# A two-layer transformer kernel: per-unit normalisation of the attention output through DRAM, and a reordered last layer

## The diff under test

OT keeps two units in place of 16. After each unit the sync engine copies numerators to NUM and the denominators, compactly, to DC (`collect`). VectorE takes the reciprocals of a pair of units (`inverse`), they go to a DRAM tensor and come back spread over the rows of each head (`publish`), and GpSimd multiplies and splits the product in two halves EHO and ELO (`halves`), already in the layout of the output product's left operand. The last unit takes another way, by TensorE (`choose`, `spread`). The output products of tiles 0 to 3, which use only the first eight units, and the steps behind them are put between the last steps of attention (`between`), where the scores use four PSUM banks in place of three. In the last layer the normalised x is transposed once and kept in float32, the logits are one product in place of three split ones, the routing weights stay unnormalised and their sum is divided out at the end, and the input scales are made directly in transposed layout. ScalarE makes the normalised x of tiles 4 to 7 (VectorE of tiles 0 to 3). The order of every engine's end is written out by hand.

```diff
+        LAST_STEPS = (UNITS - 2, 6)
+        INV = nc.dram_tensor("inv", (2, 2 * REP, DIM), F32, kind="Internal").ap()
+
...
+        LAST_TURN = key_turn(*LAST_STEPS, 0)
+        KEY_BANK = [KEYBANKS[n % 3] if n < LAST_TURN else (KEYBANKS + (2,))[(n - LAST_TURN) % 4]
+                    for n in range(len(KEY_ORDER))]
+
...
+            def collect(u, slot, pair, turn):
+
+                sp.wait_ge(sem("ot_done"), u + 1)
+                sp.wait_ge(sem("norm_done"), pair + 1)
+                for b in range(REP):
+                    rows = slice(64 * slot + HD * b, 64 * slot + HD * b + HD)
+                    sp.dma_start(NUM[rows, turn], OT[32 * b:32 * b + HD, slot]).then_inc(sem(f"on_loaded{slot}"), 16)
+                rows = slice(64 * slot, 64 * slot + 64)
+                sp.dma_start(DC[rows, turn], OT[HD::32, slot]).then_inc(sem(f"on_loaded{slot}"), 16)
+
+            def publish(pair, turn, heads=2 * REP):
+
+                sp.wait_ge(sem("inverted"), pair + 1)
+                back = INV[turn, 0:heads]
+                sp.dma_start(back.rearrange("h (m c) -> (h m) c", c=32), RC[0:heads * HD, turn]).then_inc(
+                    sem("inv_stored"), 16)
+                sp.wait_ge(sem("inv_stored"), 16 * pair + 16)
+                sp.dma_start(DEN[0:heads * HD, turn], back.rearrange("h (o c) -> h o c", o=1).broadcast_to(
+                    [heads, HD, DIM])).then_inc(sem("inv_loaded" if pair < PAIRS - 1 else "last_inv_loaded"), 16)
 
...
+            for U in range(1, UNITS - 3):
+                collect(U - 1, (U - 1) % 2, (U - 1) // 2, ((U - 1) // 2 + 1) % 2)
+                if U % 2 == 0:
+                    publish(U // 2 - 1, U // 2 % 2)
+                ahead(U, (U + 1) // 2 + 1, U % RING, True)
+            collect(UNITS - 4, 0, PAIRS - 2, 1)
             ahead(UNITS - 3, PAIRS - 1, (UNITS - 3) % RING, False)
+            collect(UNITS - 3, 1, PAIRS - 2, 1)
+            publish(PAIRS - 2, 1)
             ahead(UNITS - 2, PAIRS - 1, (UNITS - 2) % RING, False)
+            collect(UNITS - 2, 0, PAIRS - 1, 0)
+            publish(PAIRS - 1, 0, REP)
...
+            def halves(pair, rows, turn, name, n):
+
+                pool.tensor_tensor(ONF[rows], NUM[rows, turn], DEN[rows, turn], ALU.mult).then_inc(sem(name), 1)
+                pool.wait_ge(sem(name), n + 1)
+                pool.tensor_copy(EHO[rows, pair], ONF[rows]).then_inc(sem(name), 1)
+                pool.wait_ge(sem(name), n + 2)
+                pool.tensor_tensor(ELO[rows, pair], ONF[rows], f32(EHO[rows, pair]), ALU.subtract).then_inc(sem(name), 1)
+                pool.wait_ge(sem(name), n + 3)
+
+            def halves_pair(pair, turn):
+
+                pool.wait_ge(sem("inv_loaded"), pair * 16 + 16)
+                halves(pair, slice(0, P), turn, "half_step", pair * 3)
+                pool.sem_inc(sem("norm_done"), 1)
 
...
+            def norm4(t):
+                rstd(slice(t, t + 1), 3 + 2 * TT + t)
+                if t >= QT:
+                    pool.wait_ge(sem("rstd_done"), 3 + 2 * TT + t)
+                    pool.tensor_scalar(NMR[:, t:t + 1], MV[:, t, 0:1], RSTD[:, t:t + 1], -1.0, ALU.mult,
+                                       ALU.mult).then_inc(sem("nmr_done"), 1)
+
+            def add_biasf(t):
+                pool.wait_ge(sem("tail_loaded"), 16 * 3)
+                pool.wait_ge(sem(parted("xe", t)), t % QT + 1)
+                pool.tensor_tensor(X[:, t], X[:, t], BIASF[:], ALU.add).then_inc(sem("biasf_done"), 1)
+
...
+            norm4(0)
+            halves_pair(PAIRS - 2, 1)
+            norm4(1)
+            add_biasf(0)
+            norm4(2)
+            pool.wait_ge(sem("last_inv_loaded"), 16)
+            halves(PAIRS - 1, slice(0, P // 2), 0, "norm_half", 0)
+            norm4(3)
+            low_z(0)
+            low_z(1)
+            add_biasf(1)
...
+            def columns_x(t):
+                act.wait_ge(sem("te_done"), t + 1)
+                if t >= 4:
+                    act.wait_ge(sem("zi_done"), t - 3)
+                act.activation(EF[:, t % 4], PS[:, 4].rearrange("p (k t) -> p k t", k=KT), ACT.Copy).then_inc(
+                    sem("ef_done"), 1)
+
...
+            def normal_x(t):
+                act.wait_ge(sem("nmr_done"), t - QT + 1)
+                act.wait_ge(sem("te_done"), t - 1)
+                src = X[:, t].rearrange("p (C c h j) -> p C h c j", C=2, c=2, h=2)
+                dst = XE[:, t % 2].rearrange("p (C h c j) -> p C h c j", C=2, c=2, h=2)
+                for C in range(2):
+                    act.activation(dst[:, C], src[:, C], ACT.Identity, bias=NMR[:, t:t + 1],
+                                   scale=RSTD[:, t:t + 1]).then_inc(sem(parted("xe", t)) if C else sem("xe_half"), 1)
 
...
+            def inverse(pair, rows, turn):
+
+                dve.wait_ge(sem("on_loaded0"), (pair + 1) * ON_SEM)
+                if rows.stop == P:
+                    dve.wait_ge(sem("on_loaded1"), (pair + 1) * ON_SEM)
+                dve.reciprocal(RC[rows, turn], DC[rows, turn]).then_inc(sem("inverted"), 1)
+
...
+                    if s == 4 and pair is not None:
+                        inverse(pair, slice(0, P), turn)
...
+            def scaled(t):
+                dve.wait_ge(sem("o_done"), t + 1)
+                dve.tensor_tensor(EYS[:, t % 2], PS[:, out_bank(t)], SOB[:], ALU.mult).then_inc(sem("eys_done"), 1)
+
+            def made_finite(t):
+                dve.wait_ge(sem("eys_done"), t + 1)
+                finite(EYS[:, t % 2], EYP[:, t % 2], EYN[:], EFIN[:], "efinite", t)
+
+            def add_output(t):
+                dve.wait_ge(sem("efinite_done"), t + 1)
+                dve.tensor_tensor(X[:, t], X[:, t], EYP[:, t % 2], ALU.add).then_inc(sem("resid4_done"), 1)
+                dve.wait_ge(sem("resid4_done"), t + 1)
+                dve.bn_stats(ST[:, t], X[:, t]).then_inc(sem("st_done"), 1)
+                dve.wait_ge(sem("st_done"), 3 * TT + t + 1)
+                dve.bn_aggr(MV[:, t], ST[:, t]).then_inc(sem("ag_done"), 1)
+                dve.wait_ge(sem("ag_done"), 3 * TT + t + 1)
+                dve.tensor_scalar(MV[:, t, 1:2], MV[:, t, 1:2], EPS, None, ALU.add).then_inc(sem("mv_done"), 1)
+
...
+            def route_low(t):
+                dve.wait_ge(sem("rt_done"), t + 1)
+                dve.tensor_tensor(RT[RGAP:2 * RGAP, t % 4], PS[RGAP:2 * RGAP, 5, P:2 * P],
+                                  f32(RT[RGAP:2 * RGAP, t % 4]), ALU.subtract).then_inc(sem("rl_done"), 1)
+
+            def scaled_input(t):
+                dve.wait_ge(sem("cs_done"), t + 1)
+                dve.wait_ge(sem("ef_done"), t + 1)
+                if t >= 2:
+                    dve.wait_ge(sem(parted("zl", t - 2)), (t - 2) % QT + 1)
+                dve.tensor_tensor(ZI[:, t % 2], PS[:, 0].rearrange("p (k t) -> p k t", k=KT), EF[:, t % 4],
+                                  ALU.mult).then_inc(sem("zi_done"), 1)
+
+            def low_z(t):
+                dve.wait_ge(sem("zh_done"), t + 1)
+                if t >= 2:
+                    dve.wait_ge(sem("uf_done"), t - 1)
+                dve.tensor_tensor(ZL[:, t % 2], ZI[:, t % 2], f32(ZH[:, t % 2]), ALU.subtract).then_inc(sem(parted("zl", t)), 1)
+
...
+            def last_inverse():
+                dve.wait_ge(sem("den_turned"), 1)
+                dve.reciprocal(RQ[:], PS[:, 7, 0:KT * REP]).then_inc(sem("rq_done"), 1)
+                dve.wait_ge(sem("rq_done"), 1)
+                dve.tensor_copy(RB[:], RQ[:].rearrange("p (h o) -> p h o", o=1).broadcast_to([P, KT * REP, HD])).then_inc(
+                    sem("rb_done"), 1)
+
+            def last_normal():
+                dve.wait_ge(sem("rb_turned"), 1)
+                dve.wait_ge(sem("num_taken"), 1)
+                dve.tensor_tensor(ONF[P // 2:], ONF[P // 2:], PS[P // 2:, 7], ALU.mult).then_inc(
+                    sem("last_normal"), 1)
+
...
+            scaled(0)
+            made_finite(0)
+            add_output(0)
+            inverse(PAIRS - 2, slice(0, P), 1)
+            scaled(1)
+            made_finite(1)
+            normal_x(0)
+            scaled(2)
+            add_output(1)
+            made_finite(2)
+            inverse(PAIRS - 1, slice(0, P // 2), 0)
+            normal_x(1)
+            logit_max(0)
+            add_output(2)
...
+            def output(t, ks):
+                for k in ks:
+                    if t == QT and k == KT - 1:
+                        pe.wait_ge(sem("last_low"), 1)
+                    for x in (EHO, ELO):
+                        ins = pe.matmul(PS[:, out_bank(t)], x[:, KT * (t // QT) + k, P * (t % QT):P * (t % QT) + P],
+                                        SGO[:, k], start=(k == 0 and x is EHO), stop=(k == KT - 1 and x is ELO))
+                if KT - 1 in ks:
+                    ins.then_inc(sem("o_done"), 1)
+
+            def output_early(t):
                 if t == 0:
+                    pe.wait_ge(sem("sgo_done"), 1)
+                    pe.wait_ge(sem("sgf_done"), 1)
```

(315 more changed lines are left out.)

371 lines of the change are left out of this document (118 added, 253 removed).

## What the kernel has to compute

```python
# attention: q, k, v come from sign weights, softmax over 1024 keys
scores = einsum('bhqd,bhkd->bhqk', q, k) / sqrt(HEAD_DIM)
out = einsum('bhqk,bhkd->bhqd', softmax(scores), v)
y = einsum('bsi,oi->bso', out, sign(o_weight / s))
x = x + nan_to_num(y * (s * o_scale), nan=0.0, posinf=1e6, neginf=-1e6)
# last layer, on xf = layernorm(x)
routing = softmax(xf @ gate_w.T, axis=1)             # 8 experts
in_scale, out_scale = routing @ in_channel_scale, routing @ out_channel_scale
x = x + ((xf * in_scale) @ sign(weight).T * out_scale + bias)
```

## The kernel as it stood

| | value |
|---|---|
| median of three runs | 774.51 us (774.23 to 775.5) |
| the profiled execution's own time | 770.97 us |
| its span | 769.2 us |
| mean granted clock of TensorE | 0.945 |
| busy TensorE / VectorE / ScalarE / GpSimd | 687.7 / 608.7 / 394.4 / 169.7 us |

### Profiler output for the unedited kernel

One profiled execution on the slowest core, in us unless ns is written; L12 is line 12 of the kernel. 1 busy time (PEld: TensorE's weight loads), 2 busy tenths in 40 slices (PEclk: granted clock), 3 DMA queues, 4 the chain that ended last, 5 costly groups with the idle time before them and its releaser, 6 DMA issues.

```text
span 769.2 us, 10361 instructions
## 1 busy us (share of the span) xinstructions
PE 687.7 (89%) x3658; PEld 409.7 (53%) x3658; DVE 608.7 (79%) x855; ACT 394.4 (51%) x751; POOL 169.7 (22%) x158
## 2 busy tenths in 40 slices
PE   2888999999999989999999999999999988778776
PEld 2776887878888843333333333333333334456654
DVE  6898877257767877799999989999999841889983
ACT  2342232013321440688888888888888876323222
POOL 2443321123201230130201203020200000333443
PEclk9999999999999975999999999999999999877779
DMA  9613434013000479110000010000000000000011
GB/s 305 146 55 89 119 95 136 2 45 92 1 0 1 118 157 113 28 27 22 23 22 22 18 25 3 22 22 22 21 23 23 2 2 1 0 1 0 1 41 69
DMA packets 18654, 36.86 MB, mean 48 GB/s; under 512 B 4368, under 2 KB 5712, under 8 KB 18096
## 3 DMA queue, kind: packets, MB, share of 16 engines
q1 hardware_dynamic: 18608, 36.25, 19.3%
HBM read 23.39 MB, written 2.10 MB: 33 GB/s over the span
## 4 chain that ended last, share of the span: by engine, by line
PE 55%; DVE 21%; ACT 11%; issue 8%; POOL 2%; DMA 2%; POOLq 0%; DVEq 0%; SPq 0%
PE PS L1311 15%; PE PS L1298 14%; ACT sb_PR L727 9%; PE PS L1147 5%; PE PS L1148 5%; PE PS L1149 5%; DVE sb_MX L1001 4%; PE PS L1255 2%; DVE sb_XN L823 2%; PE PS L1279 2%; PE PS L1336 2%; PE PS L1337 1%; DVE sb_XE L1082 1%; DVE sb_N L868 1%; DMA sb_QS<-sb_MT 1%
## 5 line engine op out<-in xcount | busy, mean ns | idle before, releaser
L1001 DVE TENSOR_REDUCE sb_MX<-PS 128x1 f32<-128x1024 f32 x256 | 301.0, 1218 | 37.8 <-PE PS L1279 37.6
L727 ACT ACTIVATE sb_PR<-PS 128x512 f32<-128x512 f32 x512 | 265.9, 604 | 56.9 <-PE PS L1298 56.3
L1298 PE MATMUL PS<-sb_QS,sb_KS 50*128 50x512 f32 x448 | 161.2, 446 | 17.5 <-ACT sb_PR L727 8.9
L1279 PE MATMUL PS<-sb_KS,sb_QS 48*128 48x512 f32 x448 | 171.8, 462 | 0.5
L1298 PEld LDWEIGHTS PS<-sb_QS,sb_KS 50*128 50x128 f32 x448 | 72.4, 184 | 141.9 <-ACT sb_PR L727 122.5
L1311 PE MATMUL PS<-sb_PR,sb_VS 128*32 128x512 f32 x1024 | 138.0, 611 | 1.2
L1279 PEld LDWEIGHTS PS<-sb_KS,sb_QS 48*128 48x128 f32 x448 | 73.6, 184 | 6.4 <-DVE sb_MX L1001 2.7
L1147 PE MATMUL PS<-sb_XNH,sb_WH 128*128 128x512 f32 x176 | 69.6, 396 | 2.5 <-DVE sb_XNL L833 1.6
L1148 PE MATMUL PS<-sb_XNL,sb_WH 128*128 128x512 f32 x176 | 69.1, 393 | 0.0
L1149 PE MATMUL PS<-sb_XNH,sb_WL 128*128 128x512 f32 x176 | 69.1, 393 | 0.0
L510 POOL COPY sb_VS<-sb_V 128x128 f32 (+1 forms) x16 | 4.7, 291 | 171.6 <-PE PS L1311 171.3
(11 more groups left out here) (193 smaller groups left out, 1094.1 us busy)
## 6 DMA issues: line engine op xcount, KB each, us to landing
sb_QS<-sb_QP SPq DMA_DIRECT2D x96, 64.0 KB, 2.2
sb_P<-in_p SPq DMA_DIRECT2D x22, 256.0 KB, 2.8
sb_S<-in_s SPq DMA_DIRECT2D x22, 256.0 KB, 4.1
sb_KS<-sb_KP SPq DMA_DIRECT2D x6, 512.0 KB, 18.8
sb_S<-in_s SPq DMA_DIRECT2D x44, 64.0 KB, 2.5
sb_X<-in_x SPq DMA_DIRECT2D x4, 512.0 KB, 8.8
out<-sb_ZO SPq DMA_DIRECT2D x8, 256.0 KB, 2.0
sb_RAW<-in_wqkv SPq DMA_DIRECT2D x6, 256.0 KB, 3.3
```

Of the source, the lines that this page charges most:

```text
L727: act.activation(PR[:, s % 2, j], PS[:, key_bank(key_turn(U, s, j))], ACT.Exp, scale=float(HD) ** -0.5).then_inc(sem("exp_done"), 1)
L1001: dve.tensor_reduce(MX[:, par, i % LANES, i // LANES:i // LANES + 1], PS[:, b:b + 2], mybir.AxisListType.XY, ALU.max).then_inc(sem("max_do ...
L1279: ins = pe.matmul(PS[:, b + c], QS[at:at + SROWS, slot, j, P * qt:P * qt + P], keys(n // MAXT if isinstance(n, int) else None, g)[at:at + ...
L1298: pe.matmul(PS[:, key_bank(turn)], keys(U, U & (KVH - 1))[at:at + MROWS, P * s:P * s + P], QS[at:at + MROWS, U & (RING - 1), HEAD_AT[j] // ...
```

## A guess before measuring

The prediction took TensorE to bound attention and VectorE the end. Its terms, 5 + 8 + 38 + 18 = 69 us against 109, gave 40 us less, perhaps 2 returned: about 38 off 774.5, so 736 us, range 719 to 752.

## Measured

New time over old: 0.9488, so faster.

| | before | after |
|---|---|---|
| median | 775.0 us (774.23 to 775.71, four runs) | 735.47 us (732.56 to 736.96, four runs) |
| span of the profiled execution | 769.2 us | 732.4 us |
| end of the copy of the last unit to OT | 660.52 us | 665.48 us |
| from there to the end of the span | 108.7 us | 66.9 us |

The ratio is 0.9488 (95% interval 0.9464 to 0.9511). The median fell by 39.5 us and the profiled span by 36.8 us: attention ends 5.0 us later, and what follows it is 41.8 us shorter. The front of a tile is its output product, the guard against non-finite values, the residual and its statistics.

What follows compares the result with a forecast made beforehand.

Steps and rivals of the forecast that it cites:

- Bound by VectorE: End after attention: VectorE sets the pace; four tiles at about 9.5 us each in place of 12.06, 38 us together.
- the moved x of a tile: End, last four tiles: moving the normalised x (line 1082) to ScalarE takes about 1.5 us off each tile.
- last tile's way: Close of the end: the last tile's way to the store takes 18 us.
- The wait for the last unit: Between attention and the last four tiles: about 8 us of waiting for the last unit's numerators.
- Attention 5 us longer: Attention: three further output products, transposes and logits, less the transposes that go, add 5 us.
- The other side: Attention loop: VectorE waits for DRAM, 3 us in each of seven pairs; end gains only 15 us; 780 us; slower 0.04.

## Review

### Why the prediction was right in its result, and where its terms missed

The prediction said 736 us, and 735.47 us was measured, a ratio of 0.9488 to the kernel before. The mechanism was right in the main: work moved beside attention and a cheaper end. Three terms of its sum were off and cancelled, and the size of a fourth was right by luck. That the total came within 1 us is luck too.

**The main cause.** The gain has two parts of like size. The first is the place of the fronts of tiles 0 to 3 (output product, guard, residual, statistics). With them put back behind attention, all else of the change kept and the last unit's maxima loaded earlier, the kernel took 747.79 us; with them beside attention and the same order of loads it took 729.5 us. So 18.3 us come from the place of these fronts, on a VectorE that had 4.0 us of work in 20 us there. What follows attention is 29.4 us shorter for it, and attention 13.8 us longer. The second part, 26.0 us from 773.83 us to 747.79 us, remains without it, and the traces divide it about evenly (they show 24.3 us of it). What follows attention is 12.4 us shorter, since the end holds less work: VectorE was busy 85.60 us there before, and 68.83 us with all eight tiles still to do. The last two units of attention are 11.9 us shorter, since the three ticks of the old pipeline are gone from them and the scores have a fourth bank. Within this second part only the move of the normalised x of four tiles to ScalarE was priced alone, at 3.0 us (738.45 us with it back on VectorE); the rest is read from traces and was not separated by runs. The two parts make 44.3 us, more than the 39.5 us of the change, as both runs load the maxima earlier than the change does.

**Bound by VectorE.** The prediction took the end to be bound by VectorE and each of the last four tiles at 9.5 us in place of 12.06 us. The bound holds up to tile 7's statistics, where VectorE is busy for 30.23 of 31.53 us, and not behind them (10.96 of 19.14 us up to the last result). The period is 7.95 us, so this term was too dear, 38 us in place of 31.5 us. It took 1.5 us for the moved x of a tile, where the row of 16.6 us for seven tiles gives 2.4 us. It also left out the operations that the new last layer no longer has: the second split of an operand, and most of the small operations on the routing weights. And a part of the work is only later: of the eight closing operations of the last layer two lie in these 31.5 us and six behind them. This term and that of the last tile's way are therefore best taken together, 56 us predicted and 54.5 us measured. Giving VectorE back 5.6 us of work cost 2.8 us between the first operation of tile 4 and the last result. In the part that VectorE binds, 3.88 us of it came to 1.9 us, as other operations of VectorE became 2.2 us shorter.

**The wait for the last unit.** It was put at about 8 us and is 12.4 us. With the last unit's chain left out it is 5.9 us. Its chain, from the copy over the turned denominators, the reciprocals, their spreading and the two halves, therefore costs 6.5 us. The other 5.9 us are TensorE's other work and tile 4's own product. The sum named the chain and did not add its links.

**The last tile's way to the store.** It was put at 18 us; from tile 7's statistics to the end of the span it is 23.0 us. It was taken as the way of a single tile: normalised x, transpose, logits, routing, scales, product, result, residual, store. But six tiles still have their results to come there, and TensorE is busy for 17.29 of the 19.14 us up to the last one. Tile 7's normalised x is done at 712.03 us and is transposed only at 714.85 us, behind products of earlier tiles. How much of the 23.0 us is the single tile's way and how much TensorE's list, no run separates.

**Attention 5 us longer.** The size was right by luck: the copy of the last unit ends at 665.48 us, before at 660.52 us. The prediction set the fronts' products against the transposes that go. By the traces of the last two units the fronts cost 13.8 us; the old ticks that are gone, of which the sum has only the transposes, and the fourth bank, which it does not have, give back 11.9 us; and a wait that it does not have either costs 2.8 us. The chain of waits shows 3.0 us in which TensorE stood for the last unit's maxima, since the sync engine works through its list in order and stood ahead of them for a pair's reciprocals and their store. With the load moved ahead of that, attention ended 2.6 us earlier, and the kernel took 729.5 us. A prediction that had read the list of the sync engine in order would have found this.

**The other side.** The way in which the kernel could have become slower was that VectorE waits in the loop for the transfers of the normalisation, 3 us in each of seven pairs. It does not: 13 units take 277.2 us, and took 276.5 us before. The first pair's reciprocal, for one, starts at 367.67 us, 10.5 us behind the copy of the pair's second unit (357.19 us), and none of the seven full pairs' reciprocals waited for its transfer; only that of the half pair at the end did, for 2.2 us.

### What to carry to other kernels

Work from a serial end that depends on the first half of a stage can go beside the second half, on an engine that is idle there. Here that was worth 18.3 us; TensorE was not idle there, and attention became 13.8 us longer, while what follows became 29.4 us shorter. Making the end cheaper and the last steps of attention shorter gave as much again. When transfers are added to a queue that also feeds the bounding engine, put the load that this engine waits for ahead of any step that waits for another engine: the wrong order cost 3.0 us of TensorE here. Sum an end as first wait, periods and last tile's way, link by link, and ask which tiles' work is still open behind the last period, since a good total can hide three wrong terms.

### What the runs showed of the hardware

Two of VectorE's operations from SBUF took 1.50 and 1.51 us beside GpSimd's, and 0.42 us alone. VectorE and GpSimd in the timeline of the kernel after, first with GpSimd idle:

```profile
628.41 0.42 DVE L1139 TENSOR_SCALAR sb_EYN<-sb_EYS 128x512 f32<-128x512 f32 x1
628.74 0.42 DVE L1142 TENSOR_SCALAR sb_EFIN<-sb_EYS 128x512 f32<-128x512 f32 x1
...
677.53 2.72 POOL L633 TENSOR_TENSOR sb_ZL<-sb_ZI,sb_ZH 128x512 fp32r<-128x512 f32 x2 [16.68 <-ACT sb_ZH L845]
...
679.03 1.50 DVE L1139 TENSOR_SCALAR sb_EYN<-sb_EYS 128x512 f32<-128x512 f32 x1
680.21 1.47 POOL L627 TENSOR_TENSOR sb_X<-sb_X,sb_BIASF 128x512 f32<-128x512 f32 x1
680.46 1.51 DVE L1142 TENSOR_SCALAR sb_EFIN<-sb_EYS 128x512 f32<-128x512 f32 x1
```

Beside GpSimd each ends about 0.3 us after GpSimd's own (680.53 behind 680.25, 681.97 behind 681.68), as if it had waited for GpSimd to finish and then run. The operation that reads PSUM at 677.86 us beside the same GpSimd instruction took its usual 0.67 us. The Trainium skill, in "SBUF — State Buffer", section "Who interferes with whom", says that the two engines share a pair of ports which is held for a whole instruction, and that a VectorE instruction with at most one SBUF input, outside its 2-port modes, does not contend; it lists `tensor_scalar` among the operations that can enter such a mode. The trace agrees: the two delayed ones are of that kind, from SBUF to SBUF, and the one from PSUM with a single SBUF input, a `tensor_tensor`, was not delayed.

In the last steps of attention the scores have four PSUM banks in place of three, and a step is shorter there. With the fronts taken out of that stretch TensorE's line of the weighted sum came every 2.0 us (629.46, 631.45, 633.53), and before, with three banks, every 2.6 us (642.44, 645.04):

```profile
642.44 1.06 PE L1311 MATMUL PS<-sb_PR,sb_VS 128*32 128x512 f32 x8
...
644.62 0.49 PE L1298 MATMUL PS<-sb_QS,sb_KS 50*128 50x512 f32 x1 [0.45 <-ACT sb_PR L727]
645.04 1.07 PE L1311 MATMUL PS<-sb_PR,sb_VS 128*32 128x512 f32 x8
```

In each such step before, TensorE stood 0.45 us for ScalarE ahead of the fourth score product, and that wait is gone between 629.46 and 633.53 us with four banks. The ten steps from 629.46 to 650.05 us took 20.6 us, and at 2.6 us they would take 26: an estimate of about 5 us for the fourth bank, of the 11.9 us by which the last two units became shorter. No run changes the banks alone.
